# Row statistics made where X was last written, and unread TensorE products during the norms

**Profile.** How to read it: one execution, slowest core, us unless ns; L and a number is a source line. 1 busy time by engine, 2 the same in 40 slices (tenths; PEclk the granted TensorE clock), 3 DMA queues, 4 the chain that set the end, 5 groups by cost and what they waited for, 6 DMA issues and landing times. The chain is left out here.

```text
span 2477.1 us, 40288 instructions
## 1 busy us (share of the span) xinstructions
PE 2157.7 (87%) x13236; PEld 1252.3 (51%) x13236; DVE 1687.7 (68%) x4572; ACT 1320.7 (53%) x2760; POOL 374.2 (15%) x416
## 2 busy tenths in 40 slices
PE   5599999987965897892799997997899999999799
PEld 3323333237954776892533334786333333333688
DVE  4799999726656355654688874566788888884665
ACT  4527777765643334463446775324176767667322
POOL 4130010024133000523210003201100000000300
PEclk9769999998987998996879998998699999999799
DMA  1554353117440004452554320101211001010100
GB/s 53 128 139 89 76 96 58 54 52 271 140 141 22 1 0 178 140 152 65 130 63 50 48 28 22 33 1 41 60 19 18 17 16 16 19 19 1 52 18 18
DMA packets 114686, 157.47 MB, mean 64 GB/s; under 512 B 25768, under 2 KB 87720, under 8 KB 113096
## 3 DMA queue, kind: packets, MB, share of 16 engines
q1 hardware_dynamic: 108344, 138.18, 23.1%
q0 software_dynamic: 6144, 16.79, 2.1%
HBM read 101.86 MB, written 57.49 MB: 64 GB/s over the span
## 5 line engine op out<-in xcount | busy, mean ns | idle before, releaser
L1129 ACT ACTIVATE a_at_PR<-a_at_s 128x512 f32<-128x512 f32 (+3 forms) x896 | 438.5, 555 | 210.9 <-PE a_at_s L1041 161.2
L1154 DVE TENSOR_REDUCE a_at_mxp<-a_at_s 128x1 f32<-128x512 f32 x640 | 405.1, 682 | 42.7 <-PE a_at_s L1026 41.0
L1129 ACT ACTIVATE b_at_PR<-b_at_s 128x512 f32<-128x512 f32 (+3 forms) x768 | 342.5, 490 | 144.7 <-PE b_at_s L1045 99.3
L1151 DVE CUSTOM_DVE_ANT_0 b_at_junk<-b_at_s,b_at_mask 128x128 bf16<-128x128 f32 (+3 forms) x512 | 237.7, 485 | 49.7 <-PE b_at_s L1026 35.9
L1060 PE MATMUL a_at_o<-a_at_PR,a_at_VS 128*32 128x512 f32 (+3 forms) x1792 | 218.2, 559 | 0.1
L1026 PE MATMUL a_at_s<-a_at_K,a_at_Q 99*128 99x512 bf16 (+1 forms) x560 | 203.9, 374 | 6.3 <-DVE a_at_mxp L1151 3.4
L1154 DVE TENSOR_REDUCE b_at_mxp<-b_at_s 128x1 f32<-128x512 f32 x256 | 175.8, 687 | 30.7 <-PE b_at_s L1026 27.6
L1041 PE MATMUL a_at_s<-a_at_Q,a_at_K 99*128 99x512 bf16 (+3 forms) x560 | 188.9, 357 | 5.3 <-ACT a_at_PR L1129 5.1
L1060 PE MATMUL b_at_o<-b_at_PR,b_at_VS 128*32 128x512 f32 (+3 forms) x1536 | 163.7, 498 | 0.1
L1026 PE MATMUL b_at_s<-b_at_K,b_at_Q 99*128 99x512 bf16 (+1 forms) x480 | 152.6, 338 | 9.9 <-DVE b_at_mxp L1151 6.2
L1026 PE MATMUL a_at_s<-a_K,a_Q 99*128 99x512 bf16 (+1 forms) x336 | 137.0, 427 | 18.9 <-PEq L64 12.2
(11 more groups left out here) (356 smaller groups left out, 4973.7 us busy)
## 6 DMA issues: line engine op xcount, KB each, us to landing
m_xb<-xs SPq DMA_DIRECT2D x92, 128.0 KB, 2.2
ys<-m_ysb SPq DMA_DIRECT2D x92, 128.0 KB, 1.7
cuts<-a_at_w_cut SPq DMA_DIRECT2D x9, 1232.0 KB, 5.4
m_whi<-cuts SPq DMA_DIRECT2D x18, 616.0 KB, 9.7
m_wlo<-cuts SPq DMA_DIRECT2D x18, 616.0 KB, 10.8
a_at_Q<-q SPq DMA_DIRECT2D x60, 128.0 KB
a_at_K<-k SPq DMA_DIRECT2D x60, 128.0 KB
q<-a_p_q SPq DMA_DIRECT2D x48, 128.0 KB, 2.2
```

Of the source, the lines that this page charges most:

```text
L1129: act.activation(PR[:, n % 4, h, q0:CH], s2[:, bank2(q, n, h), q0:CH], ACT.Exp, scale=scale).then_inc(p_ready, 1)
L1151: dve.tensor_tensor_reduce(junk[:, bank, 0:cols], s1[:, bank, 0:cols], mask[:, CH - cols:CH], 1.0, NEG, ALU.add, ALU.max, to).then_inc(s1_ ...
L1154: dve.tensor_reduce(to, s1[:, bank, 0:cols], AX.X, ALU.max).then_inc(s1_free, 1)
```

**Old kernel.**

| what | before |
|---|---|
| median of 3 runs | 2475.76 us (2475.15 to 2476.02) |
| time of the profiled execution | 2478.96 us |
| its span in the trace | 2477.1 us |
| TensorE matmuls busy | 2157.7 us, 87% of the span |
| VectorE busy | 1687.7 us, 68% |
| ScalarE busy | 1320.7 us, 53% |
| GpSimd busy | 374.2 us, 15% |
| mean granted TensorE clock | 0.92 of full speed |

**Task.**

```python
x = x + attn_a0(layernorm(x))   # 16 heads, RMS norms inside, bias on the output
x = x + moe(layernorm(x))       # 8 experts, top 2, and a shared expert
x = x + attn_b0(layernorm(x))   # one wide head of 256, bias on the output
x = x + moe(layernorm(x))
x = x + attn_a1(layernorm(x))   # 16 heads, causal, a second affine layer norm, bias on the output
x = x + ffn(layernorm(x))       # SwiGLU of width 1024, Hadamard transform folded into the second weight
x = x + attn_b1(layernorm(x))   # 32 query heads, 8 key heads, causal, no bias
x = x + ffn(layernorm(x))
```

**Modification.** The row statistics get a tile of their own that lives as long as X. `out_projection`, `gated_ffn` (but for the last one) and `routed_ffn` call bn_stats on each tile of X after their last addition to it, on VectorE, and the five norms that follow them, and the norm inside the first routed layer, no longer do (ready is True). The first norm and the second routed layer (after `wide_attention`) still make their own. In every `normed`, TensorE multiplies the identity by two tiles of xt after each chunk's transposes, twice, and four times after the last chunk, into a PSUM bank that nobody reads. The bias of the output projection is loaded and added to X by GpSimd at the end of the attention phase instead of in `out_projection`. The loop of `wide_attention` over the two sequences is unrolled on all four engines.

```diff
--- before.py
+++ after.py
@@ -252,7 +252,6 @@
     xhi, xlo = xn
     GROUPS = [(0, 1), (1, NCH)]
     with Phase(nc, name) as ph:
-        stats = ph.sb("stats", [P, NT, 6])
         mv = ph.sb("mv", [P, NT, 2])
         var_eps = ph.sb("var_eps", [P, 2, NT])
         root = ph.sb("root", [P, 2, NT])
@@ -263,6 +262,7 @@
         cols = ph.sb("cols", [P, 2, KT])
         full = ph.sb("full", [P, 2, KT, CH])
         turned = [ph.psum(f"turned{u}", [P, KT, CH]) for u in range(2)]
+        spare = ph.psum("spare", [P, CH])
         loaded, step, rooted, scales = ph.sem("loaded"), ph.sem("step"), ph.sem("rooted"), ph.sem("scales")
         scaled = ph.sem("scaled_even"), ph.sem("scaled_odd")
         turn, hi_out, lo_out, fulls = (ph.sem(n) for n in ("turn", "hi_out", "lo_out", "fulls"))
@@ -318,11 +318,12 @@
                 for g, (c0, c1) in enumerate(GROUPS):
                     a, b = c0 * TPC, c1 * TPC
 
-                    for t in range(a, b):
-                        if source is not None and t % TPC == 0:
-                            dve.wait_ge(x_in[t // TPC], 16)
-                        ins = dve.bn_stats(stats[:, t, :], X[:, t, :])
-                    chain(ins)
+                    if not ready:
+                        for t in range(a, b):
+                            if source is not None and t % TPC == 0:
+                                dve.wait_ge(x_in[t // TPC], 16)
+                            ins = dve.bn_stats(stats[:, t, :], X[:, t, :])
+                        chain(ins)
                     for t in range(a, b):
                         ins = dve.bn_aggr(mv[:, t, :], stats[:, t, :])
                     chain(ins)
@@ -361,17 +362,20 @@
                             ins = pe.transpose(turned[c % 2][:, k, t * P:(t + 1) * P],
                                                xt[:, n, k * P:(k + 1) * P], ident[:, :])
                     ins.then_inc(turn, 1)
+                    for _ in range(2 if c + 1 < NCH else 4):
+                        pe.matmul(spare[:, :], ident[:, :], xt[:, c * TPC:c * TPC + 2, :].rearrange("p t d -> p (t d)"),
+                                  start=True, stop=True)
 
             @block.scalar
             def _(act):
-                per = 4 + 5 * double
+                per = 4 + 5 * double - ready
 
                 def roots(g):
                     a, b = (c * TPC for c in GROUPS[g])
-                    act.wait_ge(step, per * g + 3)
+                    act.wait_ge(step, per * g + 3 - ready)
                     act.activation(root[:, 0, a:b], var_eps[:, 0, a:b], ACT.Sqrt).then_inc(rooted, 1)
                     if double:
-                        act.wait_ge(step, per * g + 7)
+                        act.wait_ge(step, per * g + 7 - ready)
                         act.activation(root[:, 1, a:b], var_eps[:, 1, a:b], ACT.Sqrt).then_inc(rooted, 1)
 
...
@@ -852,6 +856,9 @@
         ph.sems.append(fetched)
         qk_in = [fetched] + [ph.sem(f"qk_in{u}") for u in range(1, R)]
         filled = ph.sem("filled")
+        if base is not None:
+            X, b_out = base
+            bb, bb_in = ph.sb("bb", [P, D]), ph.sem("bb_in")
         s1_full, s1_free, m_red, m_cut, m_ok = (ph.sem(n) for n in ("s1_full", "s1_free", "m_red", "m_cut", "m_ok"))
         s2_full, p_ready, pv_done = (ph.sem(n) for n in ("s2_full", "p_ready", "pv_done"))
         ot_ready, ox_full, recd, o_free = (ph.sem(n) for n in ("ot_ready", "ox_full", "recd", "o_free"))
@@ -957,6 +964,8 @@
                 expert(0)
                 expert(1)
                 maxima((0, 0))
+                if base is not None:
+                    sp.dma_start(bb[:, :], b_out.partition_broadcast(P)).then_inc(bb_in, 16)
                 for dst, src in fills:
                     sp.dma_start(dst, src).then_inc(filled, 16)
                 over_quads(sp, quad)
@@ -1013,6 +1022,10 @@
                     cut(i + 1)
 
                 over_quads(pool, quad)
+                if base is not None:
+                    pool.wait_ge(bb_in, 16)
+                    for t in range(NT):
+                        pool.tensor_tensor(X[:, t, :], X[:, t, :], bb[:, :], ALU.add)
 
             @block.tensor
             def _(pe):
@@ -1220,30 +1233,16 @@
                 over_quads(dve, quad)
 
 
-def out_projection(nc, name, X, O, ident, weight, bias=None):
+def out_projection(nc, name, X, O, ident, weight, stats):
 
     quads = O.shape[2] // B
     whi, wlo = weight.hi, weight.lo
     with Phase(nc, name) as ph:
-        bb = ph.sb("bb", [P, D])
         ohi, olo = ph.sb("ohi", [P, 2, KT, P], F32R), ph.sb("olo", [P, 2, KT, P], F32R)
         turned = ph.psum("turned", [P, 2, CH])
         py = ph.psum("py", [P, 2, CH])
-        loaded, added = ph.sem("loaded"), ph.sem("added")
         turn, hi_ok, lo_ok, mul, out = (ph.sem(n) for n in ("turn", "hi_ok", "lo_ok", "mul", "out"))
         with nc.Block() as block:
-            @block.sync
-            def _(sp):
-                if bias is not None:
-                    sp.dma_start(bb[:, :], bias.partition_broadcast(P)).then_inc(loaded, 16)
-
-            @block.gpsimd
-            def _(pool):
-                if bias is not None:
-                    pool.wait_ge(loaded, 16)
-                    for t in range(NT):
-                        pool.tensor_tensor(X[:, t, :], X[:, t, :], bb[:, :], ALU.add).then_inc(added, 1)
-
             @block.tensor
             def _(pe):
                 def turned_tile(n):
@@ -1279,10 +1278,12 @@
             def _(dve):
                 def summed(n):
                     dve.wait_ge(mul, n + 1)
-                    if bias is not None:
-
-                        dve.wait_ge(added, n + 1)
                     dve.tensor_tensor(X[:, n, :], py[:, n % 2, 0:D], X[:, n, :], ALU.add).then_inc(out, 1)
+
+                def statistics(n):
+
+                    dve.wait_ge(out, n + 1)
+                    dve.bn_stats(stats[:, n, :], X[:, n, :])
 
                 for n in range(NT):
                     dve.wait_ge(hi_ok, n + 1)
@@ -1291,10 +1292,14 @@
                                       ALU.subtract).then_inc(lo_ok, 1)
                     if n >= 1:
                         summed(n - 1)
+                    if n >= 2:
+                        statistics(n - 2)
                 summed(NT - 1)
-
-
-def gated_ffn(nc, name, X, xn, experts, out=None):
+                statistics(NT - 2)
+                statistics(NT - 1)
+
+
+def gated_ffn(nc, name, X, xn, experts, stats, out=None):
 
 
 
@@ -1384,6 +1389,13 @@
                     ts = slice(c * TPC, (c + 1) * TPC)
                     dve.tensor_tensor(X[:, ts, :], py[n % 2][:, :, :], X[:, ts, :], ALU.add).then_inc(y_out, 1)
 
+                def statistics(c):
+
+                    if out is None:
+                        dve.wait_ge(y_out, (c + 1) * E)
+                        for t in range(c * TPC, (c + 1) * TPC):
+                            dve.bn_stats(stats[:, t, :], X[:, t, :])
+
                 for n in range(N):
                     dve.wait_ge(sg_ok, n + 1)
                     if n >= 2:
@@ -1394,8 +1406,11 @@
                     dve.wait_ge(hi_ok, n + 1)
                     dve.tensor_tensor(hlo[:, n % RH, :], hf[:, n % 2, :], f(hhi[:, n % RH, :]),
                                       ALU.subtract).then_inc(lo_ok, 1)
+                    if n >= 2 and (n - 1) % E == 0:
+                        statistics((n - 2) // E)
                 add(N - 2)
                 add(N - 1)
+                statistics(NCH - 1)
 
 
 NE = 8
...
@@ -1783,14 +1798,23 @@
                     dve.wait_ge(weighing, weighed[0])
 
                 def statistics(a, b):
+
+                    ins = None
                     for t in range(a, b):
-                        ins = dve.bn_stats(stats[:, t, :], X[:, t, :])
+                        if not ready:
+                            ins = dve.bn_stats(stats[:, t, :], X[:, t, :])
                     return ins
 
+                def statistics_after(n):
+
+                    dve.wait_ge(added, n + 1)
+                    dve.bn_stats(stats[:, n // 2, :], X[:, n // 2, :])
+
                 def variances(g, ins):
 
                     a, b = GROUPS[g]
-                    chain(ins)
+                    if not ready:
+                        chain(ins)
                     for t in range(a, b):
                         ins = dve.bn_aggr(mv[:, t, :], stats[:, t, :])
                     chain(ins)
@@ -1913,6 +1937,8 @@
                 def add(n):
                     h, t, m = n // (2 * HT), n // 2 % HT, n % 2
                     dve.wait_ge(back_in[n % GR], 16 * (n // GR + 1))
+                    if m == 0 and n:
+                        statistics_after(n - 1)
                     if m == 1:
                         dve.wait_ge(added, n)
                     x = X[:, h * HT + t, :]
@@ -1961,6 +1987,7 @@
                         add(i - ADD_AT)
                 for n in range(min(2 * HT, STEPS - ADD_AT), 2 * NT):
                     add(n)
```

(41 more changed lines are left out.)

**After the run.** About level: a run takes 0.22% less time than it did.

| what | before | after |
|---|---|---|
| median of the runs taken together (12 each) | 2475.61 us | 2469.55 us |
| lowest to highest run | 2471.90 to 2478.56 us | 2467.24 to 2471.74 us |
| ratio after/before, 95% interval | | 0.9978 (0.9970 to 0.9985) |
| profiled execution, span | 2478.96 us, 2477.1 us | 2468.93 us, 2467.2 us |

The change takes 6.1 us off (2475.61 - 2469.55), 0.22%, by its interval 3.7 to 7.4 us. The two profiled executions lie 10.0 us apart; single runs of either kernel scatter by some 3 us around the median, so the traces are read stage by stage here, and not by their spans. The page of after: busy times (TensorE, then the others), and the granted clock in tenths, in 40 slices.

A forecast was written before the change was run, and what follows sets the result against it. VectorE was taken to set the pace in the six norms and at the ends of the stages before them. Terms 15 + 2 - 6 + 6 - 6 gave about 11 to 12 us less: likeliest 2464 us, range 2454 to 2472.

The forecast's parts named there:

- The norms' own saving: Five norms lose their statistics: 3.5 to 4 us on each FFN and the 32-head norm, 2 on two others, about 15.
- small deductions: In the norms: ScalarE's table load covers about 0.6 us of the first wait; the second square root waits behind ScalarE's first xhi.
- a fixed discount of 2 us on two norms: Wide head's and causal 16-head norms: only 2 us each, as GpSimd cutting weights stretched a small VectorE operation to 1.72 us.
- The first routed layer: At its start it loses the statistics of eight tiles, about 2 us saved.
- The unread products: Norm ends a microsecond later, 6 us in all; next stages' faster clock returns 2 us per FFN, less for projections, about 6.
- the bound of 0.85 us: Unread products in the norms: 512 columns take at least 0.85 us at the low clock, from 128-column transposes every 0.22.
- Statistics elsewhere: bn_stats in three output projections, about 2 us each, less 1 in two for the bias, plus FFN and routed tails: 6 lost.
- The tail of the FFN: End of the FFN, where statistics are added: listed at 1.5 us within the 6 lost.
- the tails of the routed layers: Ends of the routed layers, where statistics are added: 0.4 us each within the 6 lost.
- The unrolled loop and the moved bias: Wide attention's unrolling worth nothing, TensorE crossing the loop's edge without a gap; bias moved out saves 1 us in each of two output projections.
- the strongest way to no gain: Unread products take twice their bound, clock falls at each barrier, output projections slow 4 us each: 2475 us; same 0.14, slower 0.03.

**Why the prediction had the right direction and twice the size.**

The forecast was 2464 us, 11 to 12 less than before; measured were 2469.55, 6.1 less, by the interval 3.7 to 7.4. The main cause of the gain is the row statistics, which VectorE no longer makes at the start of a norm, where TensorE waits for them: with them moved alone the kernel took 2469.94 us (ratio 0.9983, 0.9974 to 0.9992). The main cause of the missing half is GpSimd, which cuts weights during the norms and holds VectorE: with that cutting held back in both kernels the change was worth 10.75 us (2469.22 against 2458.47), about 1.4 of it because holding back slows the kernel before in one norm. That this comes near the forecast is chance, since the forecast was made with the cutting where it was.

**The norms' own saving, forecast 15 us, was 8.5: this is the step that failed.** It was forecast as the time of bn_stats, less small deductions. The two FFN norms gave 3.5 and 2.9 us to their last xlo, for a forecast of 3.5 to 4. The 32-head norm gave 1.25 for a forecast of 3.5 to 4, the wide head's 0.8 for 2, the causal 16-head one 0.1 for 2. In these three GpSimd cuts projection weights, with instructions of up to 3.5 us. In the wide head's norm of the kernel before, GpSimd's long instruction lay partly beside bn_stats and bn_aggr, which it did not slow: three bn_stats and twelve bn_aggr took 1.06 and 0.90 us while it ran. Taking bn_stats away let VectorE reach the scaling earlier, and the long instruction now ran beside that: four tiles in 5.81 us, where six take 2.02 with GpSimd held back.

The prediction had seen such a hold (a 128x12 operation of 1.72 us) and booked it as a fixed discount of 2 us on two norms; it is a wait for an end that the change doesn't move (9.99 us after the start of the wide head's norm before, 10.26 after), so an earlier VectorE only waits longer: its operations are stretched there by some 4.7 us in place of 2.7, and in the 32-head norm, for which no such discount was made, by 2.7 in place of 0.7. The Trainium skill says, on the page "SBUF — State Buffer" under "Who interferes with whom", that VectorE and GpSimd share a port pair as an exclusive lock, which VectorE needs for a tensor_scalar in a two-port mode or for two inputs in SBUF against a GpSimd instruction that reads SBUF; whoever starts first keeps it for the whole instruction. The trace agrees: the scaling and the small operations on 128x12 stretch to GpSimd's end, and an xlo with one input in PSUM takes 1.22 us beside GpSimd's 3.46 while two with both inputs in SBUF take 5.53 in place of 2.46.

In the causal 16-head norm this hold grew by only 1.1 us. There VectorE waits 3.46 us, in place of 0.35, for the second square root behind ScalarE's first chunk; the prediction had named that wait, but not that it is longer in this norm than in the others, where it was 1.7 to 1.95 us. And the unread products take 1.0 us ahead of the last xlo: with them removed this norm saved 1.1 us and not 0.1.

**The first routed layer, forecast 2, gave 0.7 at its start**: from its first VectorE instruction to the end of its first xlo it took 5.97 us before (556.61 to 562.58) and 5.24 after (559.43 to 564.67). Only the four bn_stats of its first group (1.41 us) stood on that path. Of these only 0.9 came back up to the first square root, because ScalarE's table load of 1.28 us at the start of the stage ends no earlier: it now ends at 560.68, after VectorE's var_eps (560.51).

**The unread products, forecast at 6 of cost and 6 given back, about even, were in the changed kernel near even or a little worse.** Without them it took 2467.38 us, with them 2469.55; the intervals overlap. Both halves were seen. The products lengthen four norms by 1.1 us past the last xlo and the wide head's by 0.7, 5.1 together. Against the changed kernel without them it is 7.2 us in all, because they also delay the last xlo of the two 16-head norms, by 1.2 and 1.0. That the four last end about a microsecond late was luck: the bound of 0.85 us was meant for the low clock, where a product takes two records 0.85 us apart, twice the bound (3.31 us for two products in the last norm), but by the norm's end the clock has risen and they are 0.43 apart. In return the granted clock at the FFN's start is 1.00 instead of 0.51, so that the last FFN takes 2.35 us less, the other about 1.6 and the 32-head projection 1.7. Nothing comes back where the next stage soon waits for something else: the wide head's has twelve fast products and then waits for a DMA and for 6.46 us of bias additions, and the causal projection stops after its fast products and falls back.

```profile
1182.29 0.39 PE L220 MATMUL a_p_pq<-a_xlo,a_w_hi 128*128 128x512 f32 x1
...
1184.87 0.62 PE L220 MATMUL a_p_pq<-a_xhi,a_w_hi 128*128 128x512 f32 x1 [2.18 <-ACT a_p_q L612]
1185.29 0.63 PE L220 MATMUL a_p_pq<-a_xhi,a_w_lo 128*128 128x512 f32 x1
```

In this timeline of TensorE in the changed kernel the product takes 0.39 us, the engine then waits 2.18 for ScalarE, and the same product takes 0.62. Alone on the kernel before the products cost 5.7 us or more (ratio 1.0023, 1.0014 to 1.0032); why more than in the changed kernel is not settled. Their price depends on what else the norm waits for.

**Statistics elsewhere, forecast to cost 6, cost some 3 or less.** The output projections were booked at 2 us each, less 1 in the two that lose their bias. From the 32-head one to its norm it took 21.69 us, before 21.73, but 20.73 to 20.93 in three other runs that keep this stage, so its price is some 0.8; the other two took 0.3 and 0.5 more, within their scatter. A third operation of 0.42 us per tile fitted largely into VectorE's waits for TensorE and ScalarE, and a tile still came about every 1 us. The tail of the FFN, 1.4 us, came as forecast; the tails of the routed layers, 0.4 each in the forecast, cost nothing (4.05 and 3.98 us from the last addition to the next norm, before 4.07 and 4.03). This error of about 3 us was to the good and hid part of the other.

**The unrolled loop and the moved bias, forecast at nothing and 2 us**, are about 2.5 us together by the difference of two experiments whose intervals overlap. The traces show neither. With only the loop unrolled the wide stage took 193.46 us, before 196.61, but three other runs with the loop kept had 194.25 to 194.63, and with it unrolled it took up to 194.81. That the loop is worth nothing fits this; what the bias is worth stays open.

By these readings the sum is -8.5 - 0.7 + 0.4 (the first norm, longer to its last xlo) + 5.1 - 5.65 + 1.4 + 1.6 (output projections) = -6.35 us; the medians say -6.1 (3.7 to 7.4). The two profiled executions lie 10 us apart and each term can be off by some tenths, so the sum agrees better than its terms warrant. Of the strongest way to no gain, only the products at twice the bound came about, and only at the low clock; the output projections slowed by less than 1 us each, and after the last norm the clock stood at 1.00.

**What to carry to other kernels.**

Work that is taken from the head of a stage's critical engine is worth its time only as far as nothing else ends at a fixed time behind it: look which other engine's instruction runs beside the removed work, and whether the operation that moves up into its place is one that it holds. An engine with spare time can still set the pace through the moment at which it runs: holding GpSimd's cutting back until VectorE had scaled its tiles was worth 11 us on the changed kernel, nearly twice the whole change, and 4 to 5 us on the kernel before. Unread products that keep the clock up paid here only ahead of the two FFNs, whose long rows of products follow at once (0.8 and 0.65 us of longer norm for 1.6 and 2.6 back). Ahead of the 32-head projection they came out even; ahead of the two 16-head projections and the wide head they cost 2.3, 1.0 and 1.0 us, and nothing came back that stands clear of the scatter.

**What the runs showed of the hardware that was not expected.**

- VectorE's bn_stats and bn_aggr weren't slowed by GpSimd's 3.42 us instruction beside them (three bn_stats 1.06 us, twelve bn_aggr 0.90 us; the twelve also take 0.90 in the norm of the moved statistics alone, ahead of GpSimd's first instruction), while a 128x12 operation beside one took 1.72 us in place of 0.17 and four scalings 5.81 us, where six take 2.02.
- A float32 product of 512 columns, identity by tiles, appears as two records, and at full clock eight of them (four products) take 3.60 us. At the low clock the records came 0.85 us apart, at full clock 0.43, while a transpose of 128 columns came every 0.21 at the low clock.
- Four unread products at the end of a norm carried the full clock across a barrier with TensorE idle for 0.80 us (first products 0.47 and 0.39 us), but a wait of 2.18 us a little later was followed by products of 0.62 us. The Trainium skill, "TensorE: Matmul & The Clock Gate", under "What's actually happening", names two levels, 1.2 and 2.4 GHz; the granted clock of 0.50 to 0.51 and of 1.00 in these stretches agrees.
